# Two graph layers on one core: later loads of x, a bias split on two engines, shorter index lots and gathers that start three blocks ahead

## The edit

The x loads wait for the first window gather; the bias is split by GpSimd (sums) and ScalarE (copies); the digits are cut after the first group is decoded, with the comparisons between them; index lots of layer one hold two blocks; the first 12 blocks have statistics one ahead and gathers three ahead, the next ten two and four, the next ten three and five; the second group is drawn in steps 0 to 6 instead of -4 to 3; the order of the first steps (`starting`) holds for 20 steps instead of 10.

```diff
-LOT = (5, 3)
+LOT = (2, 3)
-START_AHEAD = (1, 1, 1, 1, 2, 2, 2, 3, 3, 3)
+START_AHEAD = (1,) * 12 + (2,) * 10 + (3,) * 10
+STARTING = 20
-    BEGIN = {2: 3, 3: 17, 4: 31, 5: 45, 6: 58}
+    BEGIN = {2: 7, 3: 20, 4: 33, 5: 46, 6: 59}
+    def gathered_in(k):
+        return due(k + GATHER_AHEAD - STATS_AHEAD, STATS_AHEAD)
-        return 1 if k == 2 else next((g for g in BEGIN if BEGIN[g] + 11 == k), None)
+        return 1 if k == 5 else next((g for g in BEGIN if BEGIN[g] + 11 == k), None)
...
+            sp.wait_ge(s_win[0], 16)
             for s in range(EARLY):
                 load(0, 0, s)
...
+            pool.wait_ge(s_w, 64)
+            nc.gpsimd.tensor_tensor(bsum[0:1, 0, :], brow[0:1, 0, :], brow[0:1, 1, :], ALU.add).then_inc(s_bsum, 1)
+            for k in range(2):
+                pool.wait_ge(s_bpart, k + 1)
+                nc.gpsimd.tensor_tensor(bsum[0:1, (k + 1) % 2, :], bsum[0:1, k % 2, :], bpart[0:1, k, 0, :], ALU.subtract
+                                        ).then_inc(s_bsum, 1)
...
-                gathers(l, turn, off + GATHER_AHEAD)
+                for i in gathered_in(off) if l == 0 else (off + GATHER_AHEAD,):
+                    gathers(l, turn, i)
...
-            digit(0)
-            digit(1)
+            for k in range(3):
+                act.wait_ge(s_bsum, k + 1)
+                nc.scalar.copy(bpart[0:1, k, :, :], bsum[0:1, k % 2, :]...).then_inc(s_bpart, 1)
             take_codes(0)
-            for n in range(2, 2 * len(CUTS)):
+            for n in range(2 * len(CUTS)):
                 digit(n)
...
-                if k == -4:
+                if k == -1:
                     marks(1)
-                if k == -3:
+                if k == 0:
+                    read_products()
                     code_links(1)
                     draw(1, 0)
-                if -2 <= k <= 0:
-                    draw(1, 2 * k + 5)
-                    draw(1, 2 * k + 6)
-                if k == 1:
+                if 1 <= k < 4:
+                    draw(1, 2 * k - 1)
+                    draw(1, 2 * k)
+                if k == 4:
                     draw(1, 7)
                     double(1)
-                if k == 3:
+                if k == 6:
                     decode(1)
-                if k == -1:
-                    read_products()
-                if k == 4:
+                if k == 8:
                     add_products()
...
-            dve.wait_ge(s_edges, 48)
-            cut_digit(0)
-            cut_digit(1)
             marks(0)
             code_links(0)
             for r in range(SLOTS // 8):
                 draw(0, r)
             double(0)
-            cut_digit(2)
+            dve.wait_ge(s_edges, 48)
+            cut_digit(0)
             dve.wait_ge(s_const, 7)
             decode(0)
...
-            for n in range(3, 2 * len(CUTS)):
+            for n in range(1, 2 * len(CUTS)):
                 cut_digit(n)
-            compare_edges()
+                if n < 4:
+                    compare_edges(n - 1)
...
-            split_bias()
...
-                starting = off < len(START_AHEAD)
+                starting = off < STARTING
```

More of the change, by code:

```diff
@@ L366, in gnn @@
         s_bias = sem("bias_placed")
+        s_bsum = sem("bias_rests_ready")
         s_tab = sem("group_tables_ready")
@@ L465, in _ @@
             sp.wait_ge(s_found, 2)
-            sp.wait_ge(s_facts, 2)
+            sp.wait_ge(s_facts, 4)
             sp.wait_ge(s_digits, 2 * len(CUTS))
@@ L705, in _ @@
             nc.scalar.copy(wnT[:, :], p_O[2][:, D:2 * D]).then_inc(s_wcopied, 1)
-            digit(0)
-            digit(1)
+            for k in range(3):
+                act.wait_ge(s_bsum, k + 1)
+                nc.scalar.copy(bpart[0:1, k, :, :], bsum[0:1, k % 2, :].rearrange("p (j d) -> p j d", j=1
+                                                                                  ).to_broadcast([1, GT, D])).then_inc(s_bpart, 1)
             take_codes(0)
-            for n in range(2, 2 * len(CUTS)):
+            for n in range(2 * len(CUTS)):
                 digit(n)
@@ L835, in _ @@
             turn_codes(0)
-            pe.wait_ge(s_facts, 2)
+            pe.wait_ge(s_facts, 4)
             pe.wait_ge(s_digits, 2 * len(CUTS))
@@ L1042, in _ @@
             V.memset(bias3[:, :], 0.0).then_inc(s_blank, 1)
+            V.memset(SRC1[:, :, NB:], 0)
+            V.memset(SRC[:, :, NB:], 0).then_inc(s_pad, 1)
             def point(n):
@@ L1067, in cut_digit, with compare_edges @@
                                 ALU.bitwise_and).then_inc(s_part, 1)
[L1069 to L1073, removed]
+            def compare_edges(n):
+                op = (ALU.is_gt, ALU.not_equal, ALU.is_equal)[n]
+                V.tensor_tensor(facts[:, n, 0:EC], ed[:, :], (en, en, es)[n][:, :], op).then_inc(s_facts, 1)
             def marks(b):
@@ L1148, in join_links @@
                     done(V.tensor_reduce(rowsum[:, 6:7], joint[:, 1:2, :], AX.X, ALU.add))
[L1150 to L1160, removed]
             def read_products():
@@ L1292, in _ @@
             double(0)
-            cut_digit(2)
+            dve.wait_ge(s_edges, 48)
+            cut_digit(0)
             dve.wait_ge(s_const, 7)
             decode(0)
-            V.memset(SRC1[:, :, NB:], 0)
-            V.memset(SRC[:, :, NB:], 0).then_inc(s_pad, 1)
-            for n in range(3, 2 * len(CUTS)):
+            for n in range(1, 2 * len(CUTS)):
                 cut_digit(n)
-            compare_edges()
+                if n < 4:
+                    compare_edges(n - 1)
             V.memset(parts1[:, :], 1.0 / P)
```

## What the kernel has to compute

```python
h = jnp.maximum(_layernorm(x), 0.0)
out = h @ W_self.T + b_self
neigh = h[dst] @ W_neigh.T + b_neigh          # row, col = src, dst
agg = segment_sum(neigh, src, n)
count = clip(segment_sum(ones, src, n), 1.0)
x = x + out + agg / count                      # layer one
h = jnp.maximum(_layernorm(x), 0.0)
deg = segment_sum(ones, dst, n);  norm = deg[src]**-0.5 * deg[dst]**-0.5
x = x + relu(segment_sum(h[src] * norm[:, None], dst, n))   # layer two
```

## Baseline

| | before |
|---|---|
| time, median of 3 runs | 1184.25 us (1183.15 to 1186.97) |
| the profiled execution's own time | 1182.97 us |
| its span | 1181.2 us |
| busy: PE, DVE, ACT, POOL | 89%, 90%, 92%, 73% |
| ACT busy in 180 to 300 us, 300 to 600 us | 119.62, 291.39 us |
| DVE statistics, six instructions (start-up) | 2.08 us |
| DVE scaling and adding of results, four a block | 0.69 and 0.68 us |
| one draw on DVE (MAX8, match load, replace) | 0.37 + 0.09 + 0.35 us |
| one indirect gather on POOL, busy, plus issue gap | 0.94 + 0.30 us |
| the last row on POOL, its two instructions | 0.45 and 0.54 us |

### Its profile

One profiled execution on the slowest core, in us unless ns is written; L12 is line 12 of the kernel. 1 busy time (PEld: TensorE's weight loads), 2 busy tenths in 40 slices (PEclk: granted clock), 3 DMA queues, 4 the chain that ended last, 5 costly groups with the idle time before them and its releaser, 6 DMA issues.

```text
span 1181.2 us, 30369 instructions
## 1 busy us (share of the span) xinstructions
PE 1055.8 (89%) x9406; PEld 954.4 (81%) x9406; DVE 1057.5 (90%) x3040; ACT 1082.7 (92%) x2871; POOL 863.7 (73%) x1151
## 2 busy tenths in 40 slices
PE   1388999999999999999999993799999999999998
PEld 1377999999899988989889892688888888888886
DVE  7779989989889989989989853899999999999995
ACT  2378999999999999999999991999999999999997
POOL 4767777777777777777777724888888888888870
PEclk9689999999999999999999997555555555555555
DMA  6325666767676676667667626699999999999983
GB/s 209 119 71 165 209 195 209 222 187 214 192 214 192 193 214 188 198 208 200 211 196 216 184 101 245 181 290 297 290 279 291 285 284 290 284 285 287 290 274 126
DMA packets 82231, 259.39 MB, mean 220 GB/s; under 512 B 19986, under 2 KB 20356, under 8 KB 82116
## 3 DMA queue, kind: packets, MB, share of 16 engines
q1 hardware_dynamic: 58948, 210.86, 57.3%
q0 software_dynamic: 22400, 46.91, 13.6%
q10 hardware_dynamic: 768, 0.20, 0.1%
HBM read 152.93 MB, written 104.37 MB: 218 GB/s over the span
## 4 chain that ended last, share of the span: by engine, by line
ACT 42%; POOL 20%; PE 13%; issue 11%; DVE 10%; DMA 4%; POOLq 0%; DVEq 0%; ACTq 0%
POOL X L633 16%; ACT p_O L733 16%; ACT work L733 15%; ACT p_T L733 8%; PE p_O L904 4%; PE p_O L916 3%; DVE ST L1323 3%; DMA X<-in_x,IDX 3%; PE p_T L879 2%; POOL work L595 2%; POOL work L591 2%; PE p_T L854 2%; DVE area L1376 2%; DVE p_O L1366 1%; ACT area L748 1%
## 5 line engine op out<-in xcount | busy, mean ns | idle before, releaser
L733 ACT ACTIVATE work<-X,shift,scale 128x128 f32<-128x128 f32 x1372 | 565.9, 515 | 1.8 <-DVE shift L1357 1.8
L633 POOL DMA_INDIRECT X<-in_x,IDX x392 | 388.5, 991 | 128.3 <-issue 99.3
L1323 DVE BATCH_NORM_STATS2 ST<-X 128x6 f32<-128x256 f32 x1176 | 408.3, 416 | 28.0 <-DMA X<-in_x,IDX 25.9
L633 POOL DMA_INDIRECT X<-x_table,IDX x294 | 284.3, 967 | 76.4 <-issue 61.6
L962 PE MATMUL p_O<-work 32*128 32x128 f32 x2112 | 274.2, 436 | 42.9 <-DVE work L1340 25.2
L962 PEld LDWEIGHTS p_O<-work 32*128 32x128 f32 x2112 | 235.8, 323 | 81.3 <-ACT work L733 30.5
L904 PE MATMUL p_O<-wnT,area 128*128 128x128 f32 x1568 | 217.6, 282 | 0.4 <-DVE area L1376 0.3
L916 PEld LDWEIGHTS p_O<-wsT,area 128*128 128x128 f32 x1568 | 206.4, 192 | 7.5
L733 ACT ACTIVATE p_O<-X,shift,scale 128x128 f32<-128x128 f32 x528 | 207.4, 450 | 0.4 <-DVE shift L1357 0.3
L916 PE MATMUL p_O<-wsT,area 128*128 128x128 f32 x1568 | 207.0, 275 | 0.0
L904 PEld LDWEIGHTS p_O<-wnT,area 128*128 128x128 f32 x1568 | 192.6, 194 | 0.9 <-DVE area L1376 0.9
(11 more groups left out here) (165 smaller groups left out, 992.3 us busy)
## 6 DMA issues: line engine op xcount, KB each, us to landing
x_table<-area SPq DMA_DIRECT2D x98, 528.0 KB
X<-x_table SPq DMA_DIRECT2D x98, 528.0 KB, 6.0
X<-in_x SPq DMA_DIRECT2D x98, 512.0 KB, 4.4
out_x<-area SPq DMA_DIRECT2D x98, 512.0 KB
X<-in_x,IDX POOLq DMA_INDIRECT x392
X<-x_table,IDX POOLq DMA_INDIRECT x294
moved<-held SPq DMA_DIRECT2D x32, 12.2 KB
es<-in_src SPq DMA_DIRECT2D x1, 488.5 KB, 3.6
```

The source lines that it names most:

```text
L633: nc.gpsimd.indirect_dma_start(got(s)[:, k, 0:w], None, table, bass.IndirectOffsetOnAxis(ap=IDX[:, s, k:k + 1], axis=0)).then_inc(gathered ...
L733: last = nc.scalar.activation(o, row(l, s, r), ACT.Relu, bias=shift[:, s, r:r + 1], scale=scale[:, s, r:r + 1])
L1323: last = V.bn_stats(ST[:, s, r:r + 2, :].rearrange("p r k -> p (r k)"), pair.rearrange("p r c -> p c r"))
```

## On the chip

New time over old: 1.0093, so slower.

| | before | after |
|---|---|---|
| time, median of 10 runs | 1184.41 us (1183.15 to 1187.69) | 1195.34 us (1192.98 to 1200.4) |
| ratio to before | | 1.0093 (1.0076 to 1.011) |
| the profiled execution's own time, and its span | 1182.97, 1181.2 us | 1199.19, 1197.4 us |
| last row of layer one normalised by GpSimd | 696.50 us | 712.76 us |
| from there to the end of the span | 484.7 us | 484.6 us |

The change made the kernel slower by 11 us. All of it lies in layer one: from the last row's start to the end both profiled executions need the same time. The profiled execution of after is 4 us above its median, so the traces tell of 16 us where the runs tell of 11.

What follows compares the result with a forecast made beforehand. The prediction took GpSimd's work list to bound layer one and summed -8.6 us removed, +7 us copies and +6 us waits for statistics to +4 us, so 1188 us, between 1176 and 1199 us.

Steps and rivals of the forecast that it cites:

- GpSimd's list sets the end of layer one: Layer one: GpSimd hardly waits from 50 to 700 us, so it ends with GpSimd's work plus a five-block tail.
- Removed, 8.6 us: Layer one's start: gather chain 3 us earlier, 4.6 us table wait gone, 1 us from less traffic; minus 8.6 us.
- Copies, 7 us for 29: Layer one on GpSimd: lots of two mean 49 index copies instead of 20, 0.27 us each, about 7 us added.
- GpSimd's waits for statistics in the first eight blocks, 6 us: First blocks of layer one: GpSimd waits for VectorE's statistics, 0.5 to 1 us a block, 6 us in all.
- The early start of the rows, 17 us: First row of layer one near 37 us instead of 54.30 us; not worth 17 us, since GpSimd had not been waiting.
- The strongest way to the other side: First blocks: GpSimd never waits, copies hide in its issue gaps, 8.6 us come through, about 1176 us; faster given 0.27.

## Afterwards

### Why the prediction was right in its direction and too small

**The cause.** The change makes the kernel 11 us slower, 1195.34 us against 1184.41 us, for two reasons. GpSimd, which from 300 us to the last rows of layer one hardly waits for another engine, got 29 index copies more; and in steps 20 to 28 the new constants close a ring of waits between VectorE, ScalarE and TensorE. With lots of five from block 30 on and the starting order kept to step 29, the changed kernel takes 1186.62 us, so 8.7 us of the 11 come back. What either repair gives back alone is not settled. By the medians of four and six executions it is 1.6 us for the lots and 2.6 us for the order, but these executions spread over 4 to 6 us; by the traced executions it is 7.8 and 9.4 us, and 14.8 us for both. Measured on top of the other repair, the order is worth 7.2 us and the lots 6.2 us.

**GpSimd's list sets the end of layer one: right.** With the lots alone changed to two, the kernel before took 1194.46 us against 1185.75 us, although the copies were the only work added. In the trace of before, only 1.9 us of GpSimd's idle time from 300 to 640 us ended with another engine's work. The profile's page hides this: it gives GpSimd 73% busy and ScalarE 92%, because the 0.30 us between one gather and the next are no busy time. The Trainium skill, "Perfetto Trace Analysis", section "Identifying the Most-Contended Engine", takes the engine with the highest occupancy, and counts occupancy for GpSimd as a fair measure of how close it is to its roofline. By that rule ScalarE would be the limit here; the experiment decides for GpSimd.

**Removed, 8.6 us: right within 1 us.** The gathers began at 24.96 us instead of 27.75 us, 2.8 us where 3 were forecast, and GpSimd's 4.6 us wait for the second group's link table did not occur again. For the third part, 1 us from less traffic, the first four gathers, from the first start to that of the fifth, took 6.0 us instead of 6.6 us.

**Copies, 7 us for 29: a little small.** Forecast were 0.27 us each, from the copy's 0.20 us and the longer gap behind it; 29 of them make 7.8 us, and the sum took 7. Two traces that differ from block 30 on only in the lots (and in the third group's drawing two steps earlier) give 6.1 us for 20 copies, 0.3 us each, and the times give 6.2 us. Changed alone, the lots cost 8.7 us net of the 4.6 us wait that they also remove, so some 13 us, where 29 copies at 0.3 us make 9. The traced execution of that kernel has 6.2 + 4.6 = 10.8 us, with two waits of 1.8 and 1.0 us for TensorE and VectorE that the kernel before does not have; the rest was not traced.

**GpSimd's waits for statistics in the first eight blocks, 6 us: there, but hardly seen in the time.** Its waits for VectorE's shifts were 7.4 us, in eight places before 110 us. With the gathers six ahead again, and the ring out of the way, only 0.7 us of them was left there and 4.1 us of waits followed up to 195 us; yet the time fell by no more than 2.1 us, from 1192.78 to 1190.7 us, which the spread of the runs covers. That the waits come from the statistics one block ahead in twelve blocks is likely, but no run undid that part.

**The early start of the rows, 17 us, is worth nothing: right only without the ring.** The first row came 18.5 us earlier. With the gathers six ahead it came 3.2 us earlier, and the kernel took 1202.94 us, 7.6 us more than the changed kernel; with the ring opened too, 1190.7 us, so there the early start bought nothing. What helps in the changed kernel is that the gathers put off are made up for in three steps that issue the gathers of two blocks: behind the last of them the ring is gone, after four long steps instead of nine.

**The step that failed: what the new tables do beyond the first blocks.** The prediction priced "some eight blocks" and stopped there. It did not follow the longer table of statistics against `STARTING` and the place of the root in ScalarE's step. In steps 20 to 28 the root stands ahead of ScalarE's copies and waits for statistics made in the same step, 16.1 us in six places between 195 and 250 us; a step takes up to 9.2 us where in the kernel before it took 6.7 us at the median. The ring is the term that was missing from the sum. It costs 12.2 us with gathers six ahead (1202.94 against 1190.7 us) and 7.2 us once the later copies are fewer (1193.78 against 1186.62 us). The constant that opens it moves VectorE's draws too, so which of the two moves closes it stays open. The strongest way to the other side, that the copies hide in GpSimd's gaps, is refuted by the lots alone.

Not settled: the last 2.5 us between 1186.62 us and the 1184.16 us of before beside it. Nine copies more before block 30, the waits of the first blocks and the earlier start all fall into it, and no run takes them apart.

### What to carry to other kernels

Before an engine is called idle, ask what ended its gaps: GpSimd at 73% busy hardly ever waited for another engine, and 29 small copies more cost 8.7 us. On such an engine a batch made smaller costs its fixed price each time, however short the instruction gets. When a table shifts an operation to another step, check in which order every engine meets it in that step, not only in the first ones: an early consumer in front of a late producer closes a ring, and it shows as all engines idling together. And when single executions of one kernel differ by 5 us, four of them do not size an effect of 3 us.

### What was not expected of the hardware

A copy of 128x8 integers on GpSimd took 211 ns and one of 128x20 205 ns, so its length hardly mattered. And the ring slowed TensorE itself, in the traced execution of the changed kernel. TensorE idled some 1.6 us in every step (9.8 us before six aggregations), and the granted clock was 0.84 from 205 to 225 us, where before it was 1.00, so part of the stretch ran at the 1.2 GHz level and not at 2.4 GHz. The falls follow the idle time: TensorE idled for 1.75 us up to 222.99 us, the clock was 1.00 from 223 to 224 us, 0.50 from 225 to 227 us and 1.00 again from 229 us on. Eight matmuls at L921 took 2.05 us at 224.24 us, and eight of the same took 1.06 us at 228.76 us. From 229 to 255 us the clock stayed at 1.00, and a turn of the ring took 8.3 us instead of 9.2. The Trainium skill, "Perfetto Trace Analysis", section "GPSIMD Engine Instruction", advises to time GpSimd by the spacing of starts, since its reported spans are unreliable. The traces agree: in the changed kernel the row's first operation is given as 437 to 1012 ns, with a median of 450, while the starts of two gathers in a row stand 1.23 to 1.27 us apart in 189 of 297 cases.
